# The first feed-forward layer (shared network and selected experts) as one stage with tokens in partitions

**Profiler page.** The page is one execution under the profiler, slowest core; times in us unless marked ns, Lnnn a source line. Parts: engine busy times, 40 slices in busy tenths (PEclk is TensorE's granted clock), DMA queues, the critical chain, the costliest instruction groups (busy, mean ns, idle before and its releaser), DMA issues. The chain is left out here.

```text
span 3120.4 us, 36006 instructions
## 1 busy us (share of the span) xinstructions
PE 2449.2 (78%) x12656; PEld 1653.0 (53%) x12656; DVE 1337.8 (43%) x2244; ACT 854.7 (27%) x1581; POOL 576.1 (18%) x577
## 2 busy tenths in 40 slices
PE   4999798477765654569988884899888778589996
PEld 3444444355554442369976653555556444556664
DVE  5777312455643444367535113345424433522222
ACT  1555312132211322133314321233323121122221
POOL 3011101433321000143101553000011000022222
PEclk6999899689986777579987995899987888589998
DMA  3000000100002010200002223000000000431113
GB/s 71 1 1 1 28 0 14 13 1 1 1 1 78 29 34 12 90 0 1 1 21 87 64 72 79 1 1 1 1 10 23 0 0 0 172 120 32 34 31 99
DMA packets 46784, 95.68 MB, mean 31 GB/s; under 512 B 18579, under 2 KB 29836, under 8 KB 44727
## 3 DMA queue, kind: packets, MB, share of 16 engines
q1 hardware_dynamic: 27656, 58.30, 5.7%
q0 software_dynamic: 15728, 26.42, 3.3%
q10 hardware_dynamic: 3256, 9.00, 1.0%
HBM read 70.89 MB, written 22.80 MB: 30 GB/s over the span
## 5 line engine op out<-in xcount | busy, mean ns | idle before, releaser
L593 PE MATMUL m_ps<-m_w,m_xt 128*128 (+1 forms) x744 | 294.2, 536 | 0.4 <-issue 0.4
L942 DVE TENSOR_TENSOR m_hid<-m_act_g,m_ps 128x229 f32<-128x229 f32 (+1 forms) x168 | 64.6, 385 | 386.5 <-ACT m_act_g L762 386.5
L627 PE MATMUL m_ps<-m_w,m_ht 114*128 (+2 forms) x744 | 182.7, 386 | 14.5 <-ACT m_y L783 14.4
L593 PEld LDWEIGHTS m_ps<-m_w,m_xt 128*128 128x128 f32 (+1 forms) x744 | 134.8, 192 | 102.0 <-issue 86.4
L2955 DVE TENSOR_REDUCE ta_mx<-ta_ps_s 128x2 f32<-128x1024 f32 x128 | 150.6, 1219 | 48.7 <-PE ta_ps_s L2798 48.7
L1678 PE MATMUL sb_ps<-sb_uh,s_abc 128*128 128x276 f32 x768 | 152.4, 295 | 5.7 <-POOL sb_ul L1784 5.5
L627 PEld LDWEIGHTS m_ps<-m_w,m_ht 114*128 114x128 f32 (+2 forms) x744 | 133.9, 191 | 36.1 <-issue 20.8
L699 POOL DMA_INDIRECT s_y<-m_y,m_slot x84 | 83.3, 992 | 329.5 <-ACT m_y L783 309.3
L2913 ACT ACTIVATE ta_pt<-ta_ps_s 128x1024 f32<-128x1024 f32 x128 | 124.7, 1023 | 67.0 <-PE ta_ps_s L2814 66.3
L1678 PEld LDWEIGHTS sb_ps<-sb_uh,s_abc 128*128 128x128 f32 x768 | 124.1, 191 | 7.3 <-POOL sb_ul L1784 3.6
L762 ACT ACTIVATE m_act_g<-m_ps 128x229 f32<-128x229 f32 (+2 forms) x186 | 65.8, 354 | 176.0 <-PE m_ps L593 175.8
(11 more groups left out here) (755 smaller groups left out, 5329.6 us busy)
## 6 DMA issues: line engine op xcount, KB each, us to landing
m_w<-in_m_w SPq DMA_DIRECT2D x8, 2144.0 KB
m_w<-in_m_w SPq DMA_DIRECT2D x1, 5120.0 KB
f0e_w<-in_f_w SPq DMA_DIRECT2D x27, 128.0 KB, 2.1
f0e_gate<-s_gate SPq DMA_DIRECT2D x9, 256.0 KB, 3.3
tx_w<-in_L_txt_w SPq DMA_DIRECT2D x2, 1024.0 KB, 5.9
s_extra<-f0r_zero SPq DMA_DIRECT2D x1, 2016.0 KB
s_rows<-f0r_rows SPq DMA_DIRECT2D x2, 1008.0 KB
f0x_rows<-s_extra SPq DMA_DIRECT2D x1, 2016.0 KB
```

The source lines that it names most:

```text
L593: mm = nc.tensor.matmul(ps[0:n, u_bank(q, c), 0:2 * (f1 - f0)], xt[q % 2][:, k, 0:n], both[:, :, k, f0:f1], start=(k == 0), stop=(k == KD ...
L627: mm = nc.tensor.matmul(ps[0:n, Y_BANK, 0:D], ht[q % 2][0:FT[f], f, 0:n], of[0:FT[f], f * D:(f + 1) * D], start=(f == 0), stop=(f == NF - 1))
L942: v.tensor_tensor(hid[q % 2][:, f0:f1], act_g[q % len(act_g)][:, f0:f1], ps[:, u_bank(q, c), f1 - f0:2 * (f1 - f0)], ALU.mult).then_inc(hi ...
```

**Timings so far.**

| What | Value |
|---|---|
| median of 3 runs | 3124.7 us |
| the profiled execution's own time | 3122.23 us |
| its span in the profile | 3120.4 us |
| PE (TensorE matmuls) busy | 2449.2 us (78%) |
| DVE (VectorE) busy | 1337.8 us (43%) |
| ACT (ScalarE) busy | 854.7 us (27%) |
| POOL (GpSimd) busy | 576.1 us (18%) |
| mean granted TensorE clock | 0.851 of full |

**Task.**

```python
def _ln(x, g, b):
    mu = jnp.mean(x, axis=-1, keepdims=True)
    var = jnp.mean(jnp.square(x - mu), axis=-1, keepdims=True)
    return (x - mu) * jax.lax.rsqrt(var + EPS) * g + b

x1 = jnp.einsum('btd,hd->bth', x, sw1) + sb1
x2 = jnp.einsum('btd,hd->bth', x, sw2) + sb2
sh = _ln(jax.nn.silu(x1) * x2, s_ln_g, s_ln_b)
shared_out = jnp.einsum('bth,dh->btd', sh, sw3) + sb3
x_moe = x[index_b, index_t]
shared_scores = jax.nn.sigmoid(x_moe @ sg_w.T + sg_b)
expert_scores = jax.nn.sigmoid(x_moe @ eg_w.T + eg_b)
top1_idx = jnp.argmax(expert_scores + exp_bias, axis=-1)
top1_score = jnp.take_along_axis(expert_scores, top1_idx[:, None], axis=-1)
weights = jax.nn.softmax(jnp.concatenate([shared_scores, top1_score], axis=-1), axis=-1)
shared_w, expert_w = (weights[:, 0], weights[:, 1])
shared_moe_out = shared_out[index_b, index_t] * shared_w[:, None]
h1 = jnp.einsum('md,ehd->meh', x_moe, ew1) + eb1
h2 = jnp.einsum('md,ehd->meh', x_moe, ew2) + eb2
z = _ln(jax.nn.silu(h1) * h2, sel_ln_g, sel_ln_b)
out_all = jnp.einsum('meh,edh->med', z, ew3) + eb3
expert_out = jnp.take_along_axis(out_all, top1_idx[:, None, None], axis=1)[:, 0]
final_out = shared_out.at[index_b, index_t].set(shared_moe_out + expert_out * expert_w[:, None])
```

**Patch.** All five blocks become one. All weights of the 9 networks are loaded at the start and stay in SBUF. The work is cut in 18 units: 6 of the shared network over all tokens (three tiles of 122 tokens each) and 12 of the selected tokens (128 tokens and three of the nine networks each). The order is three shared units, twelve selected, three shared. In a unit the tokens lie in partitions and 3 x 128 hidden values along the free dimension. The biases enter the accumulation as a product of ones with a diagonal matrix, split in a high and a low fp32r part. Mean and variance are sums along the free dimension on VectorE. The reciprocal root is a bit-shift guess and three Newton steps on 3 numbers per token, one step on VectorE and two on GpSimd. GpSimd scales the hidden tile by the root, times the gate for selected tokens. The tile is then turned by TensorE, copied by ScalarE, and multiplied by weights that already hold the norm's gain. The norm's offset and the last bias come in as one column or, for selected tokens, as one 9-row product with the gates. The nine selected contributions add up in PSUM, token-major, so the rows are scattered without turning. The zero block that is stored as background is one row, repeated by the transfer. The index arithmetic comes ahead of the norm on VectorE.

```diff
+class SelectedWeights:
...
+    def scalar(self, act, experts):
+        ac = self.g.nc.scalar
+        act.wait_ge(self.landed, 16 * self.LOADS)
+        act.wait_ge(self.cleared, 2)
+        for e in experts:
+            for n in range(2):
+                ac.activation(self.high[:, n, e, :], self.g.ident[:], ACT.Identity,
+                              scale=self.vec[:, e, n:n + 1]).then_inc(self.high_done, 1)
+            ac.copy(self.betas[:, e, e:e + 1], self.vec[:, e, 3:4])
+            ac.activation(self.w3g[:, e, :], self.w3[:, e, :], ACT.Identity,
+                          scale=self.vec[:, e, 2:3]).then_inc(self.laid, 1)
+    def vector(self, dve, experts, before):
+        for i, e in enumerate(experts):
+            for n in range(2):
+                dve.wait_ge(self.high_done, 2 * (before + i) + n + 1)
+                last = self.g.nc.vector.scalar_tensor_tensor(
+                    self.low[:, n, e, :], self.g.ident[:], self.vec[:, e, n:n + 1], self.high[:, n, e, :].bitcast(F32),
+                    ALU.mult, ALU.subtract)
+            last.then_inc(self.low_done, 1)
...
+    def column(self, pe, to):
+        pe.wait_ge(self.landed, 16 * self.LOADS)
+        for m in range(KD):
+            mm = self.g.nc.tensor.matmul(to[:, m:m + 1], self.w3[:, NE, m * P:(m + 1) * P], self.vec[:, NE, 3:4],
+                                         start=True, stop=True)
+        mm.then_inc(self.summed, 1)
...
+    def rows(self, pe, to):
+        mm_ = self.g.nc.tensor.matmul
+        n = NE + 1
+        pe.wait_ge(self.laid, n)
+        for m in range(KD):
+            mm_(to[0:n, m * P:(m + 1) * P], self.vec[:, :, 4 + m:5 + m].rearrange("p e a -> p (e a)"), self.g.ident[:], start=True,
+                stop=False)
+            for e in range(n):
+                mm = mm_(to[0:n, m * P:(m + 1) * P], self.betas[:, e, :], self.w3[:, e, m * P:(m + 1) * P], start=False, stop=(e == NE))
+        mm.then_inc(self.summed, 1)
...
+def newton(engine, chain, halves, root, tmp):
+    chain.step(engine.tensor_tensor(tmp, root, root, ALU.mult))
+    chain.step(engine.tensor_tensor(tmp, tmp, halves, ALU.mult))
+    chain.step(engine.tensor_scalar(tmp, tmp, -1.0, 1.5, ALU.mult, ALU.add))
+    chain.step(engine.tensor_tensor(root, root, tmp, ALU.mult))
...
+def selected_ffn(g):
...
+    THIRDS = (NE + 1) // 3
...
         def _(sp):
             for a, b in loads:
                 sp.dma_start(a, b).then_inc(landed, 16)
+            w.sync(sp)
             sp.wait_ge(zeroed, 1)
             blank = dram["s_extra"][0:NT, :].rearrange("(p t) d -> p t d", t=RT)
             for lo, hi in LANES:
-                sp.dma_start(blank[lo:hi], zero[lo:hi]).then_inc(stored, 16)
+                sp.dma_start(blank[lo:hi], zero[lo:hi].to_broadcast([hi - lo, RT, D])).then_inc(blanked, 16)
             view = dram["s_rows"].rearrange("(t p) d -> p t d", p=RN)
             for n in range(2):
                 sp.wait_ge(rows_copied, half * (n + 1))
                 for lo, hi in LANES:
                     sp.dma_start(view[lo:hi, half * n:half * (n + 1), :],
                                  rows[lo:hi, half * n:half * (n + 1), :]).then_inc(stored, 16)
-            sp.wait_ge(copied, 1)
-            sp.dma_start(dram["s_gate"], gate_t[:]).then_inc(gates_stored, 16)
-            sp.wait_ge(gates_stored, 16)
+            sp.wait_ge(stored, 64)
+            sp.wait_ge(scattered, 16 * SEL_T)
+            back = dram["s_extra"][0:NT, :].rearrange("(t p) d -> p t d", p=RN)
+            for lo, hi in LANES:
+                sp.dma_start(rows[lo:hi], back[lo:hi]).then_inc(fetched, 16)
+            sp.wait_ge(fetched, 32)
...
+            def turn_selected():
+                for t in range(SEL_T):
+                    pe.wait_ge(gathered[t], 16)
+                    if t == 0:
+                        pe.wait_ge(zt_done, FIRST_S - TURN)
+                        pe.wait_ge(w.done, 1)
+                    for k in range(KD):
+                        mm = nc.tensor.transpose(ps[:, 4 + k, t * P:(t + 1) * P], picked[:, t, k * P:(k + 1) * P],
+                                                 g.ident[:])
+                mm.then_inc(x_turned, 1)
+                pe.wait_ge(x_copied, KD)
...
+            def score_selected():
+                pe.wait_ge(landed, 16 * len(loads))
...
+            def up(u):
+                kind, t, q = units[u]
+                pe.wait_ge(w.low_done, 1 if u < FIRST_S else NE + 1)
+                if u >= 2:
+                    pe.wait_ge(hid_done, u - 1)
+                for n, (o, wt) in enumerate(((h1(u), w.w1), (h2(u), w.w2))):
+                    if kind == "S":
+                        high, low = (b[:, n, 3 * q:3 * q + 3, :] for b in (w.high, w.low))
+                    else:
+                        high, low = (b[:, n, NE:NE + 1, :].to_broadcast([P, 3, P]) for b in (w.high, w.low))
+                    mm_(o, w.ones[:, 0:tokens(u)], high, start=True, stop=False, skip_group_check=True)
+                    mm_(o, w.ones[:, 0:tokens(u)], low, start=False, stop=False, skip_group_check=True)
+                    if kind == "S":
+                        for k in range(KD):
+                            mm = mm_(o, xs[:, k, t * P:(t + 1) * P], wt[:, k, 3 * q:3 * q + 3, :], start=False,
+                                     stop=(k == KD - 1), skip_group_check=True)
+                        continue
+                    for j in range(3):
+                        at = (3 * t + j) * RN
+                        for k in range(KD):
+                            mm = mm_(o[:, j * P:(j + 1) * P], g.xn[:, k, at:at + RN], wt[:, k, NE, :], start=False,
+                                     stop=(k == KD - 1), skip_group_check=True)
+                mm.then_inc(up_done, 1)
+            def turn(u):
+                r = tokens(u)
+                pe.wait_ge(z_done, u + 1)
+                if u >= 2:
+                    pe.wait_ge(zt_done, u - 1)
+                for j in range(3):
+                    mm = nc.tensor.transpose(ps[:, 4 + u % 2, j * r:(j + 1) * r], z[0:r, u % 3, j, :], g.ident[0:r, 0:r])
+                mm.then_inc(turned, 1)
+            def down(u):
+                kind, t, q = units[u]
+                pe.wait_ge(zt_done, u + 1)
+                if kind == "D":
+                    pe.wait_ge(y_took, of_end[u])
+                    if u == 1:
+                        pe.wait_ge(act_in, 1)
+                    for m in range(KD):
+                        mm = mm_(ps[:, 6 + m, 0:3 * RN], w.w3g[:, NE, m * P:(m + 1) * P], zt[:, u % 2, 0:3 * RN],
+                                 start=True, stop=True)
+                    mm.then_inc(y_done, 1)
+                    return
+                o = ps[:, 6, 0:D]
+                if q == 0:
+                    pe.wait_ge(y_took, FIRST_S + t)
+                for j in range(3):
+                    mm_(o, zt[:, u % 2, j * P:(j + 1) * P], w.w3g[:, 3 * q + j, :], start=(q == 0 and j == 0), stop=False)
+                if q == THIRDS - 1:
+                    if t == 0:
+                        pe.wait_ge(gates_copied, 1)
+                    mm_(o, gate_t[:, t * P:(t + 1) * P], w.last[:], start=False, stop=True).then_inc(y_done, 1)
+            for i in range(NU + OUT):
+                if i == FIRST_S:
+                    turn_selected()
+                if i == FIRST_S + 1:
+                    score_selected()
+                if i < NU:
+                    up(i)
+                if i == FIRST_S + OUT:
+                    pe.wait_ge(y_took, FIRST_S)
+                    w.rows(pe, ps[:, 7])
+                if i == FIRST_S + OUT + 1:
+                    turn_gates()
+                if 0 <= i - OUT < NU:
+                    down(i - OUT)
+                if 0 <= i - TURN < NU:
+                    turn(i - TURN)
+            pe.wait_ge(hid_done, NU)
...
+            def silu(u):
+                act.wait_ge(up_done, u + 1)
+                if u >= 2:
+                    act.wait_ge(z_done, u - 1)
+                ac.activation(hid[0:tokens(u), u % 2], by_tile(h1(u)), ACT.Silu).then_inc(silu_done, 1)
+            def square(u):
+                r = tokens(u)
+                act.wait_ge(centred, u + 1)
+                ac.activation(sq[0:r, u % 2], hid[0:r, u % 2], ACT.Square).then_inc(squared, 1)
+            def take_turned(u):
+                act.wait_ge(turned, u + 1)
+                n = 3 * tokens(u)
+                ac.copy(zt[:, u % 2, 0:n], ps[:, 4 + u % 2, 0:n]).then_inc(zt_done, 1)
+            for i in range(NU + TURN):
+                if i < NU:
+                    silu(i)
+                if 0 <= i - TURN < NU:
+                    take_turned(i - TURN)
+                if i < NU:
+                    square(i)
+                if i < FIRST_S:
+                    w.scalar(act, prepared[i])
+                if i == FIRST_S:
+                    act.wait_ge(act_in, 1)
+                    ac.activation(lg[:], lg[:], ACT.Sigmoid).then_inc(act_done, 1)
```

(205 more changed lines are left out.)

356 lines of the change are left out of this document (67 added, 289 removed).

**After the run.** Run time went down by 5.4%.

The changed kernel takes 2964.15 us (median of 4 runs, 2954.36 to 2966.25) against 3128.35 us for the kernel before in 4 runs (3124.07 to 3140.43). The ratio is 0.9463 with a 95% interval of 0.9428 to 0.9499: about 5.4% faster, 164 us by the medians.

The account below looks back on a forecast made before the run. A serial chain through every engine for each expert and four barriers were taken as the bound. Start at 985, plus 24, 100, 8, 10 and 20, ends the layer at 1147 instead of 1307: 160 us less, 2965 us, range 2930 to 3005.

Parts of the forecast that it names:

- That TensorE would set the pace: Overlapped units of the new block: TensorE has the most work per unit, 6.3 us, against VectorE about 5 and GpSimd 3.2.
- The pace itself: Overlapped units after the first three: some 6.7 us each, TensorE's 6.3 us with its waits.
- the first products: TensorE's start of each unit: eight products of 384 columns, about 4.5 us, priced from 379 ns for 256 columns.
- Turning and output product: TensorE's remaining work in each unit, after the eight products: 1.8 us.
- Layer start to the first unit: Norm, turned rows and index steps moved ahead, from 948 to 985: 37 us.
- Three first units: Start of the block, slower since ScalarE and VectorE also prepare eight experts' weights: 3 x 8 = 24 us.
- Fifteen units with the routing: Remaining units of the block: 15 x 6.7 = 100 us, plus 8 us for the routing in the middle.
- Draining: End of the block, after the paced units: 10 us.
- Read-back and addition: End of the layer, kept by the change: stays near 20 us.
- the chain product, reciprocal, root, scaling, product: Expert and shared blocks before: a serial chain through every engine for each expert, said to bound the layer of 359 us.
- four barriers: Layer before the change: said to bound it together with the serial chain; no separate size given.
- The way in which it would have ended slower: Units do not overlap and the clock stays low: 18 us each, 18 of them 324, 3155 us; chance of slower 0.03.

**Why the prediction was right.**

The forecast was 2965 us, from 160 us less in this layer, and 2964.15 us were measured, 164 us less than before. The agreement is closer than the steps behind it deserve, since several errors cancel. The main cause of the gain is the overlap of 18 units: with the same new arithmetic in the same single block, all weights loaded ahead, but each unit finished before the next began, the kernel took 3153.77 us in one run, more than the 3119.63 us of the kernel before on that chip. This shows that the overlap is needed for the gain; how much it would give to the old arithmetic is not shown.

- **That TensorE would set the pace** was right. In the steady stretch it is busy 49.9 of 49.9 us at a granted clock of 1.00, which is the upper of its two levels. Leaving out the bias products, 0.8 us of TensorE work in each unit, shortened ten units from 51.9 to 48.3 us and the kernel to 2956.04 us, half of what they take in these units, since the next limit is close; 1.1 us more on GpSimd in each unit left it at 2963.64 us.

- **The pace itself** was put at 6.7 us, from 6.3 us of TensorE work. It was 5.0 to 5.2. The mis-sized term is that of the first products: eight with 384 columns at 0.57 us each, 4.5 us in all; the group took 3.4 us (1071.86 to 1075.23). Two errors work against each other in it. Only four of the eight are full fp32 products; the other four add the biases in fp32r and take 0.8 us together, where the forecast had 2.3. The four fp32 products take 0.65 us each, 2.6 us together, more than forecast, because a recorded instruction of 379 ns for 256 columns had been taken for a product: there were 36 such instructions for 18 products, and at the full clock they start 0.22 us apart, so that a product of 256 columns takes 0.43 us (six of them, for three output products, from 1075.23 to 1076.52). Turning and output product were put at 1.8 us and took 1.5.

- **The sum, term by term.** Layer start to the first unit: 37 us forecast, 37.4 measured. Three first units: 24 and 27.4, the turning of the gathered rows included. Fifteen units with the routing: 108 and 92.8, of which the five around the routing took 42.9 at a clock of 0.85, as the forecast has them (41.5 with 8 for the routing), and the other ten 49.9 instead of 67. Draining: 10 and 14.3; the last units have no successor that hides their round. Read-back and addition: 20 and 18.0. That makes 199 forecast and 189.9 measured, and the layer gained 169.1 us where 160 were expected: a pace put 17 us too high in ten units, against first units and draining put 8 us too low.

- **The rest of the kernel was assumed to stand still.** In the two profiled executions the layers ahead ended 5.8 us later after the change (in all eight they ended between 946.8 and 953.6 us), and those behind took about 7 us longer, so that 156.0 of the 169.1 us show in the spans (164 by the medians). The code there is the same. From the next layer's norm to the end, eight profiled executions with unchanged code there took 1799.4 to 1815.5 us. The 7 us lie within this spread, so they need not belong to the change; what causes it was not tested. That the total came within 1 us of the forecast is luck: the layer gained 9 us more than forecast, and in the profiled executions the other layers took 13 us more.

- **What bounded the kernel before** was told wrongly. The forecast named the chain product, reciprocal, root, scaling, product, and four barriers. With reciprocal and root cut to one column the experts still took 20.2 us each, and the kernel got only 16 us faster, 3103.40 us. In its trace 16.6 of the layer's 23.3 us came behind the expert block and 6.7 up to its end. The ring that showed was another: last addition of an expert, issue of the loads for the expert after next, gates landed 5.2 us later, first products, output products, last addition. The double buffer was released by the last use of the older expert and was needed at once. With all loads ahead the pace fell to 17.3 us, now that of the ring through the reciprocal, and the kernel took 3110.69 beside 3120.63 us. With both gone it fell to 13.6 us and 3064.54 us. By the medians neither edit alone gave more than 16 us, both together 56; up to the end of the expert block the traces show 6.7 and 17.4 us alone and 53.0 together. The barriers were not tested. The Trainium skill's page "Trainium Kernel Development and Optimization", section Best Practices, advises to double-buffer so that DMA overlaps with compute; here two buffers were there and the load was still on the ring: the experts went at 20.2 us each with two buffers and at 17.3 with all loads ahead.

- **The root without a function table** also took table loads off ScalarE. Before, each expert had two, 1.28 us each. The page "ScalarE: Activation LUTs" of the Trainium skill, section What ACT_TABLE_LOAD costs, gives about 2.66 us for a switch, a drain included; the trace disagrees here, since in the run with all weights loaded ahead SiLU starts 0.01 us after the table load ends (1067.09 + 1.28 to 1068.38), so a switch cost 1.3 us.

- **The way in which it would have ended slower** was no overlap at a low clock: 15 to 18 us for a unit and 3155 us. The run without overlap is just that case: 18.4 us for a unit, a clock of 0.69, and 3153.77 us. The condition did not come about, and the price of a unit was right. That the whole time agrees to about 1 us is partly chance: the layer took 379.6 us (948.7 to 1328.3) where that sum has 389.

From the first variance product of the layer's norm to that of the next norm the layer got 171.2 us shorter by the change. Loading all weights ahead and taking reciprocal and root over one column gave 67.9 us in the old layout, but the latter is not the reference's arithmetic, so this bounds what the old layout could give by these means. The other 103.3 us came with overlapping the units, with the new arithmetic and with joining the blocks, which were not separated. The parts do not simply add, since the new arithmetic without overlap gave 378.0 us, 17.5 us more than before.

**What to carry to other kernels.**

When a chain goes round four engines, split it in small equal units and keep two or three in flight: the same instructions took 18.4 us for a unit in sequence and 5.0 us overlapped, and TensorE, never idle, was granted the full clock as well (1.00 instead of 0.69). Before blaming the longest instruction for a pace, look for the last thing that each turn waits for, a buffer release followed by a load included; where two rings are close in length (20.2 and 17.3 us for an expert here), taking either away shows little and taking both a lot. Check as well which products run in which type before multiplying one price by their number. Price a product by the distance between starts in a trace, not by the duration of one recorded instruction.

**What the runs showed of the hardware.**

- At the full clock an fp32 product with 384 columns was recorded as two instructions of 0.49 us that overlap, and took 0.65 us of TensorE's time from start to start (two of them from 1073.94 to 1075.23 in the changed kernel); an fp32r one of the same shape took 0.18 us. The bias as a high and a low fp32r product, 0.35 us, therefore cost about half of one fp32 product.
- A step on 128x3 values took 0.16 to 0.17 us on VectorE and 0.19 to 0.20 us on GpSimd, and with its semaphore 0.20 and 0.28 us from start to start. GpSimd scaled 128x384 values in 0.83 us.
- TensorE's granted clock was 0.69 in the run without overlap, 0.72 in the expert block before (busy 56% of it), 0.85 in the stretch around the routing (88%) and 1.00 where it was never idle. Its busy share alone does not tell the clock: in the norm of the changed kernel it was busy 83% of the time at 0.70.
- A full-width reciprocal of 128x512 values took VectorE 3.35 us, one of 128x1 values 0.16 us.
